# Four post-normed blocks: row steps, squares and weight copies of sequence 1 in another order, waits by chunk at the last transposes

## The diff under test

On VectorE `fourier_rows(1)` comes ahead of the first reciprocal. On ScalarE `squares2(1)` comes ahead of the copy of the up weights, and the copies of the down weights come behind `x2_rows(2)`. The filler of 8 matmuls ahead of `x2_transpose(1)` has 4. At the down products the third chunk has a semaphore of its own: the product of the first two chunks waits only for their copy, and the last tile's transposes signal after the second chunk as well as after the third.

```diff
@@ -238,7 +238,7 @@
         sq3 = sem("norm3_squares"); rs3 = sem("norm3_rstd"); x3_ok = sem("x3_rows")
         xq_v = sems("x_quant_vector", NSEQ); xg_ok = sems("x_grid", NSEQ); hgrid_ok = sems("h_grid", NT); xq_tr = sem("x_quant_transposed"); xqT_ok = sem("x_quant_out")
         gu_mm = sems("gate_up", NT); hg_ok = sems("silu", NT); h_v = sems("h_quant_vector", NT)
-        h_q = sems("h_quotient", NT); h_s = sems("h_scaled_back", NT); h_tr = sems("h_transposed", NT); hqT_ok = sems("h_transposed_out", NT)
+        h_q = sems("h_quotient", NT); h_s = sems("h_scaled_back", NT); h_tr = sems("h_transposed", NT); hqT_ok = sems("h_transposed_out", NT); hqT_rest = sems("h_third_chunk_out", NT)
         z4_mm = sems("ffn_rows", NT); sq4 = sems("norm4_squares", NT); rs4_ok = sems("norm4_rstd", NT)
         yo_ok = sems("out_rows", NT)
 
@@ -685,7 +685,7 @@
                 act.wait_ge(h_tr[t], 1)
                 nc.scalar.activation(hqT[t][:, 0:2 * P], bank[UP_BANK[t]][:, 0:2 * P], ACT.Copy).then_inc(hqT_ok[t], 1)
                 if t < NT - 1:
-                    nc.scalar.activation(hqT[t][0:96, 2 * P:3 * P], bank[UP_BANK[t]][0:96, 2 * P:3 * P], ACT.Copy).then_inc(hqT_ok[t], 1)
+                    nc.scalar.activation(hqT[t][0:96, 2 * P:3 * P], bank[UP_BANK[t]][0:96, 2 * P:3 * P], ACT.Copy).then_inc(hqT_rest[t], 1)
 
             def squares4(t):
                 s, i = divmod(t, TPS)
@@ -734,13 +734,13 @@
             squares1(2)
             key_value_first(0)
             gate_weights()
+            squares2(1)
             up_weights()
-            squares2(1)
             squares2(2)
-            down_weights()
             x2_rows(1)
             x2_out(1)
             x2_rows(2)
+            down_weights()
             key(1)
             x2_out(2)
             key_first(1)
@@ -1011,8 +1011,8 @@
                                         ALU.mult).then_inc(h_s[t], 1)
 
             def last_h_out(t):
-                dve.wait_ge(h_tr[t], 1)
-                nc.vector.tensor_copy(hqT[t][0:96, 2 * P:3 * P], bank[LAST_CHUNK_BANK][0:96, 2 * P:3 * P]).then_inc(hqT_ok[t], 1)
+                dve.wait_ge(h_tr[t], 2)
+                nc.vector.tensor_copy(hqT[t][0:96, 2 * P:3 * P], bank[LAST_CHUNK_BANK][0:96, 2 * P:3 * P]).then_inc(hqT_rest[t], 1)
 
             dve.wait_ge(g_prep, 2 + 3 * NSEQ + NB)
             drive(0)
@@ -1038,8 +1038,8 @@
             key_value(0)
             key_value_scan(0)
             denominator(0)
+            fourier_rows(1)
             first_half_inverse()
-            fourier_rows(1)
             fourier_rows(2)
             inverse(0)
             first_numerator()
@@ -1306,7 +1306,8 @@
                 for j, (f, n) in enumerate(FCH):
                     b = LAST_CHUNK_BANK if t == NT - 1 and j == NFT - 1 else UP_BANK[t]
                     ins = nc.tensor.transpose(bank[b][0:n, j * P:(j + 1) * P], hv[t][:, f:f + n], ident)
-                ins.then_inc(h_tr[t], 1)
+                    if j == NFT - 1 or (t == NT - 1 and j == NFT - 2):
+                        ins.then_inc(h_tr[t], 1)
 
             def down_residual(t):
                 s, i = divmod(t, TPS)
@@ -1315,8 +1316,10 @@
 
             def down(t):
                 o = bank[G_BANK[t]][:, 0:P]
-                pe.wait_ge(hqT_ok[t], 2)
+                pe.wait_ge(hqT_ok[t], 1)
                 for j, (f, n) in enumerate(FCH):
+                    if j == NFT - 1:
+                        pe.wait_ge(hqT_rest[t], 1)
                     ins = mm(o, hqT[t][0:n, j * P:(j + 1) * P], wdT[0:n, j, :], False, j == len(FCH) - 1)
                 ins.then_inc(z4_mm[t], 1)
 
@@ -1345,7 +1348,7 @@
             gate_up_transposes()
             down_transposes()
             pe.wait_ge(kv_ok, 1)
-            keep_warm(8, V_BANK[0])
+            keep_warm(4, V_BANK[0])
             x2_transpose(1)
             key_product(1)
             value_product(1)
```

## The program it belongs to

```python
def reference(...):                      # x: [16, 256, 128]
    x = layernorm(x + ssm(x, ...))       # h = exp(A dt) h + dt x b;  y = h.c + D x
    x = layernorm(x + real(ifft(einsum(fft(x), w))) + bias)
    # time mixing, xx is x shifted by one row
    k = (x*mk + xx*(1-mk)) @ Wk.T;  v = (x*mv + xx*(1-mv)) @ Wv.T;  r = (x*mr + xx*(1-mr)) @ Wr.T
    kc = exp(min(k, 60));  wkv = dconv(kc*v);  wk = dconv(kc) + 1e-8
    x = layernorm(x + (sigmoid(r) * wkv / wk) @ Wo.T)
    xq = fp4(x);  h = silu(xq @ fp4(Wg).T) * (xq @ fp4(Wu).T)
    return layernorm(x + fp4(h) @ fp4(Wd).T)
```

## Baseline

| | us |
|---|---|
| time before, median of 2 runs | 109.4 (108.29 and 110.51) |
| time of the profiled execution | 108.01 |
| its span, slowest core (core 2) | 106.2 |
| spans of the eight cores | 104.6 to 106.2 |
| busy: DVE / PE / POOL / ACT | 91.8 / 82.9 / 71.7 / 68.8 |

### Its profile

One profiled execution on the slowest core, in us unless ns is written; L12 is line 12 of the kernel. 1 busy time (PEld: TensorE's weight loads), 2 busy tenths in 40 slices (PEclk: granted clock), 3 DMA queues, 4 the chain that ended last, 5 costly groups with the idle time before them and its releaser, 6 DMA issues.

```text
span 106.2 us, 1712 instructions; the slowest of 8 cores (104.6 to 106.2 us)
## 1 busy us (share of the span) xinstructions
PE 82.9 (78%) x533; PEld 50.7 (48%) x536; DVE 91.8 (86%) x149; ACT 68.8 (65%) x200; POOL 71.7 (68%) x93
## 2 busy tenths in 40 slices
PE   5979869956799459987439887989797959895960
PEld 3748746322375118442112225658495525545750
DVE  4469999999999979999999999989679797999810
ACT  4178765995998963868486264377688674454581
POOL 3503508999999987899998999995408500474631
PEclk9999999999859985999995569999999999999999
DMA  3983221000112110000000000000000000000011
GB/s 81 229 255 113 51 51 21 0 3 6 32 24 46 28 25 6 0 0 0 0 0 0 0 0 6 0 0 0 3 0 0 0 0 9 0 0 0 0 47 52
DMA packets 3081, 2.89 MB, mean 27 GB/s; under 512 B 512, under 2 KB 2688, under 8 KB 3072
## 3 DMA queue, kind: packets, MB, share of 16 engines
q1 hardware_dynamic: 3072, 2.78, 10.5%
HBM read 1.73 MB, written 0.26 MB: 19 GB/s over the span
## 4 chain that ended last, share of the span: by engine, by line
DVE 35%; issue 17%; PE 16%; POOL 16%; ACT 7%; SPq 3%; DMA 2%; POOLq 1%; DVEq 0%; ACTq 0%
PE bank L1082 15%; DVE hh L864 11%; DVE bank L856 8%; POOL pp L363 7%; SPq L301 3%; POOL wn L426 2%; DMA du<-part 2%; DVE ham L985 2%; ACT squared L609 1%; PE bank L1308 1%; POOL part L334 1%; POOL rest L344 1%; DVE hv L981 1%; DVE wam L834 1%; POOL hn L389 1%
## 5 line engine op out<-in xcount | busy, mean ns | idle before, releaser
L363 POOL TENSOR_TENSOR pp<-hh,crep 128x512 f32<-128x512 f32 x31 | 39.2, 1274 | 6.6 <-DVE hh L864 5.7
L864 DVE TENSOR_TENSOR_SCAN hh<-av,bank 128x512 f32<-128x512 f32 x32 | 38.6, 1208 | 0.0
L497 ACT ACTIVATE av<-bank,asc 128x255 f32<-128x255 f32 x64 | 26.7, 471 | 14.2 <-PE bank L1082 14.1
L1082 PE MATMUL bank<-du,sel 128*128 128x256 bf16 x104 | 20.1, 309 | 9.8 <-DVE hh L864 8.4
L856 DVE TENSOR_TENSOR bank<-bank,brep 128x512 f32<-128x512 f32 x32 | 21.6, 678 | 0.9 <-PE bank L1082 0.8
L1082 PEld LDWEIGHTS bank<-du,sel 128*128 128x128 bf16 x104 | 8.5, 106 | 23.3 <-DVE hh L864 13.7
L1082 PE MATMUL bank<-idle 128*128 128x512 bf16 (+1 forms) x53 | 13.1, 389 | 1.3 <-DVE idle L787 1.2
L1082 PE MATMUL bank<-pp,first 128*32 128x256 f32 x128 | 11.9, 442 | 0.0
L1082 PEld LDWEIGHTS bank<-idle 128*128 128x128 bf16 x56 | 6.0, 110 | 5.3 <-DVE idle L787 1.2
L389 POOL TENSOR_TENSOR hn<-hv,hri 128x352 f32<-128x352 f32 x3 | 2.8, 937 | 7.4 <-DVE hri L990 7.4
L371 POOL TENSOR_TENSOR rstd<-ss,nhalf 128x1 f32<-128x1 f32 (+1 forms) x9 | 5.9, 662 | 2.5 <-ACT squared L609 2.5
(11 more groups left out here) (169 smaller groups left out, 165.1 us busy)
## 6 DMA issues: line engine op xcount, KB each, us to landing
du<-part SPq DMA_DIRECT2D x24, 32.0 KB, 1.9
mat<-in_mats SPq DMA_DIRECT2D x1, 640.0 KB, 8.1
wq<-in_wq SPq DMA_DIRECT2D x1, 560.0 KB, 7.0
first<-in_first SPq DMA_DIRECT2D x1, 269.0 KB, 3.0
out_rows<-yo SPq DMA_DIRECT2D x4, 64.0 KB, 1.6
first<-in_first SPq DMA_DIRECT2D x1, 222.0 KB, 3.2
```

The source lines that it names most:

```text
L363: nc.gpsimd.tensor_tensor(seqs(pp[i % NH][:, :]), seqs(hh[i % NH][:, :]), slots(crep, i), ALU.mult).then_inc(read_g, 1)
L497: ins = nc.scalar.activation(a[:, k, 1:SEQ], dt[:, k, 1:SEQ], ACT.Exp, scale=asc[:, g:g + 1])
L864: nc.vector.tensor_tensor_scan(hh[i % NH][:, :], av[i % NB][:, :], bank[U_BANK[i % NU_BANK]][:, :], 0.0, ALU.mult, ALU.add).then_inc(state ...
L1082: return nc.tensor.matmul(o, lhsT, rhs, start=start, stop=stop, **kw)
```

## Forecast, written ahead of the run

After the recurrence no engine is saturated; a chain of short steps through sequence 1 decides. Gains of 0.47 us and perhaps 0.05 us sum to 0.5 us, subtracted from 108.3 us; expected 107.9 us, between 107.0 and 109.3.

## Timing with the edit

The kernel now needs 0.58% less time.

The changed kernel takes 107.7 us (median of 23 runs, 106.68 to 109.32), the kernel before, measured beside it, 108.03 us (median of 22 runs). The ratio is 0.9942 with a 95% interval of 0.9917 to 0.9968, which on 108.03 us is 0.63 us less, between 0.35 and 0.90. The ratio is not the quotient of the two medians (0.9969), as it compares fast executions alone and 10 of the 23 of the changed kernel, from 108.41 us up, are slow ones in which a core came late. So the times alone say little more than that the gain is well under 1 us; its size is read from the traces. The spans of the cores in the two traces are 104.2 to 105.3 us, against 104.6 to 106.2.

A forecast was written before the change was run, and what follows sets the result against it.

The forecast's parts named there:

- the main term: Scaled row of sequence 1 on ScalarE: without the down-weight copies ahead, starts at about 74.59 instead of 75.06, gaining 0.47 us.
- the second tile's squares end: ScalarE, sequence 1: these squares, ahead of the scaled rows, were claimed to still end at about 74.59.
- the earlier third chunk: Down products at the last tiles: the earlier third-chunk start was claimed to give perhaps 0.05 us.
- the copy of the last tile: Last tile: copy ends at 101.68 while TensorE runs both down products from 101.12 for 1.60 us; second product does not wait.
- the copies of 0.58 us: Moved down-weight copies on ScalarE: claimed to fit into a later idle stretch.
- the filler: TensorE ahead of the transpose: started at 73.59, took 1.67 us, would nearly meet the earlier transpose; halving it removes that.
- The forecast way to slower: TensorE: fewer fillers lower the granted clock, 1.95 us products and neighbours take twice as long, ending near 110.9 us.
- The start of 108.3 us: Whole kernel: time the gain was subtracted from, rather than the median; timed runs lay 2.2 us apart, the profiled execution took 108.01.
- the sum of 0.5 us: Whole kernel: total gain, from 0.47 us at the scaled row and perhaps 0.05 us at the third chunk.

## Afterwards

### Why the prediction was right, and where its sum was off

The main cause of the gain: before the change, the first scaled row of sequence 1 (the first instruction of `x2_rows`), which the chain of work up to the kernel's end follows, waited on ScalarE behind three copies of the down weights. Without them it would have had to wait nearly as long for GpSimd's reciprocal root, which was ready only 0.14 us ahead of the row's start (74.92 and 75.06), because a 0.95 us reciprocal on VectorE ran ahead of the first row step (`fourier_rows(1)`), of whose squares the root is made. The change took both away at once, and the row starts 5.29 instead of 5.87 us after the first clamp on VectorE behind the recurrence. The 0.59 us with which the next clamp, that of unit 1, follows (7.18 instead of 7.77 us) arrives unshortened at the last rescaling of the kernel, 23 us later (30.27 instead of 30.86 us), on all eight cores. Both parts are needed: with the copies alone put back in front of the row it came at 5.76 us, with the reciprocal alone put back at 5.75 us, where the root (5.72) and the second tile's squares (5.75) were late together. A further 0.13 us comes at the last tiles. Together it is 0.72 us by the trace, and the measured ratio of 0.9942 gives 0.63 us (0.35 to 0.90).

Point by point:

- The prediction put the main term at 0.47 us, the time for which the copies held the row, with the root ready early enough thanks to the moved reciprocal. Mechanism and size hold: the copies put back cost 5.76 - 5.29 = 0.47 us. The moved reciprocal was a condition of this, as the prediction says: with it alone put back the row came at 5.75 us.
- It had the second tile's squares end when they ended before. This step missed by 0.11 us. Before, they stood directly behind the first tile's squares on ScalarE (73.81 and 74.20) and ended 5.40 us after the clamp; with the first row step early, the first squares are long done, the second ones start 0.03 us behind their own row step (73.84 and 73.87), and end at 5.29 us. The prediction saw that VectorE still had the same work ahead of the second row step, and that step did stay where it was (its end moved from 4.84 to 4.86 us). From this it concluded that nothing behind it would move, without asking what ScalarE was waiting for at that point: it was itself, not VectorE.
- It gave the earlier third chunk 0.05 us; it is 0.13 us. It was right that the last two products run back to back and that the copy of the last tile is not waited for. But the first of the two was waiting, for the third chunk of its own tile, the last but one: weight load and matmul started together at 101.12, right after that copy's end at 101.07. With a wait of its own for the third chunk the load starts 0.13 us earlier against the last rescaling, and the first matmul follows it by 0.11 us. With these waits alone, the stretch from the last rescaling to the last squares shrank from 2.72 to 2.59 us (in the changed kernel it is 2.59 too); the times can't show so little (ratio 1.0015, 0.9986 to 1.0045). The Trainium skill, page "PSUM — Partial Sum Buffer", section "Engine vs sequencer instructions", says that on TensorE a weight load may overlap matmuls that are still in flight while the matmuls keep their order. By that rule, the trace agrees: after, the load begins at 100.19, while the matmuls of the transposes ahead of it are recorded until 100.46 (99.97 and 0.49 us), and its own matmul follows at 100.30; before, load and matmul both began at 101.12.
- It said that the copies of 0.58 us would fit into a later idle stretch of ScalarE. They do: they run behind the second tile's scaled row, and the clamp of unit 1 follows at 7.18 us, moved by as much as the row.
- It said that the filler, matmuls on zeros ahead of the transpose of the row, had to be halved for this, as it would meet the earlier transpose. With eight fillers again the row came just as early and the clamp of unit 1 0.12 us later. The forecast way to slower, a lower granted clock after fewer fillers, did not happen: the clock was 1.00 (2.4 GHz) on all eight cores from 73 to 100 us, and the products of 1.95 us took 1.95 us. The price put on it, 110.9 us, is 3.0 us over the forecast, of which these products account for 1.95 and neighbours that are not listed for the rest.
- The order of the up-weight copy, which the prediction did not price, is worth nothing beside the rest: with it put back the row came at 5.30 us.

The reading that the row of ScalarE depends on what stands ahead of it, ready or not, is what the Trainium skill says on the same page and section: the queues of ScalarE, VectorE and GpSimd are strictly first in, first out. By that rule, the trace agrees: with the copies back, the row's last input, the root, was ready at 73.70 (73.16 and 0.54 us) and the row started at 74.49.

On the total, the forecast of 107.9 us was taken from 108.3 us less 0.5, which is 107.8. The start of 108.3 us was a choice between two timed runs 2.2 us apart and a profiled one; before took 108.03 us when measured with 22 runs, and the changed kernel 107.7. That 107.9 lies so close to 107.7 is in part luck: the start was 0.27 us too high and the gain too small. What can be judged is the gain: the sum of 0.5 us was short of the trace's 0.72 us and inside the interval of the ratio, and it was short by the 0.11 us of the second tile's squares and the 0.08 us of the third chunk, up to rounding.

What is left of the chain at this place: the row now starts the moment ScalarE is done with the second tile's squares, 0.31 us after its root was ready (73.96 and 74.27). Whether putting the row ahead of those squares would bring this was not tried.

### What to carry to other kernels

Where an instruction waits for two things that end close together, here a copy ahead of it in its own list and a root on another engine ready 0.14 us sooner, removing the later one brings at most the distance to the other (here 0.12 us), and removing both brings the distance to the third (0.58 us). Removing the one that ends sooner brings nothing by itself; here it brought 0.11 us, since the earlier root came with squares, and so with copies, that ended 0.11 us sooner. When a producer moves up, read for each of its consumers what had ended last before it; one that stood behind its own neighbour moves as well. And a wait for the last of several pieces holds up the weight load of the first: give the last piece its own semaphore where the products run directly behind the copies (here 0.13 us).

### What the runs showed of the hardware

All distances behind the first clamp repeat within 0.04 us on the eight cores of each trace, while the clamp itself came anywhere from 67.5 to 71.4 us. The spread of the times, and of the cores, so arises in the recurrence, where the granted clock differs. Two cores of the run with the up-weight copy put back (core 1 with a span of 107.7 us and the clamp at 71.36, core 0 with 104.4 us and 68.06; windows, the granted clock is the third number from the end):

```profile
30.00:50.00 20.00, 15.71 (x106) 8.77 (x104) 17.04 (x20) 13.10 (x35) 16.62 (x17) 0.78 0.07 15
...
71.00:104.00 33.00, 28.50 (x184) 19.82 (x176) 27.70 (x68) 22.17 (x73) 15.30 (x21) 1.00 0.00 1
```

```profile
30.00:50.00 20.00, 14.56 (x118) 6.84 (x115) 20.00 (x24) 16.12 (x44) 19.58 (x20) 1.00 0.07 15
...
68.00:104.00 36.00, 28.38 (x180) 19.70 (x172) 27.41 (x68) 23.26 (x77) 16.14 (x23) 1.00 0.03 8
```

From 30 to 50 us, with the lower clock, VectorE is busy for 17.04 of 20 us instead of all of it; behind the recurrence the clock is full on both. That the lower clock makes the core late is read from these rows; no run changed the clock alone. So a step of a tenth of a microsecond can be settled by its distance from a mark in the trace, where ten or more timed runs leave an interval of some 0.3 us to either side.

A reciprocal of 128 by 128 elements takes VectorE 0.94 us, where adding a tensor of the same shape takes 0.29 us (78.20 in the trace of before). The Trainium skill, page "VectorE: DVE Perf Modes", section "First, the fixed hardware budget", explains a reciprocal as an iterative divide that is repeated within the pipe; the trace shows the reciprocal slower by a factor of 3.2, and no run here looked inside the pipe.
